# A six-layer local-attention stream on one core: k's projection in halves, and four pieces of work in another place

## The diff under test

Four moves, with the arithmetic left as it is. On TensorE the projection of k for tile d+3 is cut into its two banks: the first is issued between the turned q and the turned k of tile d+1; the second behind the turned k in the even tile, and behind v's projection in the odd one. On ScalarE the squares of k (tile d+2) in the even tile stand behind the emptied context instead of first. On VectorE `normed_k` stands ahead of the diagonal and the row sums instead of behind them; and in the odd tile q's rotated sum stands behind the added stream, the layer norm's scaling and the centring instead of ahead of the summed squares.

```diff
@@ TensorE, pair(u) @@
                         if exists(u, d + 1):
                             turn_q(u, d + 1)
+                        if exists(u, d + 3):
+                            project(u, d + 3, 1, (0,))
+                        if exists(u, d + 1):
                             turn_k(u, d + 1)
+                        if d == 0 and exists(u, d + 3):
+                            project(u, d + 3, 1, (1,))
                         if exists(u, d + 2):
                             project_v(u, d + 2)
-                        if exists(u, d + 3):
-                            project(u, d + 3, 1)
+                        if d == 1 and exists(u, d + 3):
+                            project(u, d + 3, 1, (1,))
@@ ScalarE, pair(u) @@
-                        if exists(u, d + 2):
+                        if d == 1 and exists(u, d + 2):
                             squares(u, d + 2, 1)
...
                         if exists(u, d - 1):
                             turned_out(CT_, u, d - 1, lambda c: ct[:, c, :])
+                        if d == 0 and exists(u, d + 2):
+                            squares(u, d + 2, 1)
                         if exists(u, d):
                             exps(u, d)
@@ VectorE, pair(u) @@
                             row_max(u, d)
+                        if ahead and even:
+                            rotated_q_sum(u, d + 2)
                         if ahead:
-                            rotated_q_sum(u, d + 2)
                             squares_summed(u, d + 2)
...
                         if not even and one is not None:
                             centred(one)
+                        if ahead and not even:
+                            rotated_q_sum(u, d + 2)
...
+                        if ahead:
+                            normed_k(u, d + 2)
                         if var:
                             diagonal(two)
                         if exists(u, d):
                             row_sums(u, d)
                         if ahead:
-                            normed_k(u, d + 2)
                             scaled_q(u, d + 2)
```

## The program it belongs to

```python
for i in range(DEPTH):                       # 6 layers
    x = attn_layer(shift_tokens(x), Wqkv[i], q_scale[i], k_scale[i], Wo[i]) + x
    x = ffn_layer(shift_tokens(x), ln_g[i], ln_b[i], W1[i], b1[i], W2[i], b2[i]) + x

def attn_layer(x, Wqkv, qs, ksc, Wo):        # 16 heads of 64
    q, k, v = split(x @ Wqkv)
    q, k = l2norm(q) * qs, l2norm(k) * ksc
    q = q * cos * scale + rotate_half(q) * sin * scale
    k = k * cos / scale + rotate_half(k) * sin / scale
    return local_attention(q, k, v) @ Wo     # windows of 32, softmax over this and the last

def ffn_layer(x, g, bln, W1, b1, W2, b2):
    xn = (x - mu) / sqrt(var + 1e-5) * g + bln
    a, gate = split(xn @ W1 + b1)
    return a * gelu(gate) @ W2 + b2
```

## The kernel as it stood

| | before |
|---|---|
| median of 3 runs, us | 3607.56 (3605.79 to 3607.59) |
| profiled execution: its time / its span, us | 3609.04 / 3607.2 |
| PE busy, us (share) | 2799.8 (78%) |
| DVE busy | 2911.4 (81%) |
| ACT busy | 2974.2 (82%) |
| POOL busy | 808.5 (22%) |
| DVE max_b waits for PE ps L1301, 1700 to 3550 us | 151.4 us in 50 waits |
| PEld ps L1267 waits for ACT q_tt, same stretch | 44.8 us in 93 waits |
| PEld ps L1259 waits for ACT k_tt, same stretch | 62.1 us in 184 waits |

### One profiled run, no edit

The page is one execution under the profiler, slowest core; times in us unless marked ns, Lnnn a source line. Parts: engine busy times, 40 slices in busy tenths (PEclk is TensorE's granted clock), DMA queues, the critical chain, the costliest instruction groups (busy, mean ns, idle before and its releaser), DMA issues. The chain is left out here.

```text
span 3607.2 us, 109689 instructions
## 1 busy us (share of the span) xinstructions
PE 2799.8 (78%) x41202; PEld 1922.3 (53%) x41203; DVE 2911.4 (81%) x5796; ACT 2974.2 (82%) x5825; POOL 808.5 (22%) x576
## 2 busy tenths in 40 slices
PE   5266666666666666667899999999999999999986
PEld 3044444444444444444566666666666666666664
DVE  5799999999999999967777777777777777777773
ACT  3899999999999999945777778787877778787774
POOL 0000000000000000014443443434343434434340
PEclk7555555555555555568999999999999999999998
DMA  0000000000000000012222222222222222222221
GB/s 22 7 8 8 8 7 8 7 7 7 7 8 8 8 8 8 4 47 54 57 58 70 58 58 72 56 63 54 74 53 59 69 59 64 50 74 54 64 50 35
DMA packets 93508, 134.37 MB, mean 37 GB/s; under 512 B 32512, under 2 KB 34688, under 8 KB 92928
## 3 DMA queue, kind: packets, MB, share of 16 engines
q1 hardware_dynamic: 93312, 131.89, 14.9%
HBM read 20.62 MB, written 1.05 MB: 6 GB/s over the span
## 5 line engine op out<-in xcount | busy, mean ns | idle before, releaser
L371 PE MATMUL ps<-q_stack,k_stack 72*128 72x128 bf16 x2048 | 415.4, 290 | 294.1 <-ACT exps_t_a L438 290.4
L423 ACT ACTIVATE junk_act<-scores,points 128x1024 bf16<-128x1024 f32 x512 | 582.2, 1147 | 34.5 <-DVE points L500 34.4
L371 PEld LDWEIGHTS ps<-q_stack,k_stack 72*128 72x128 bf16 x2048 | 276.2, 136 | 382.4 <-issue 367.0
L1506 ACT ACTIVATE exps_b<-ps,less_max,rnorm_q_scaled 128x64 f32<-128x64 f32 x1536 | 464.1, 440 | 18.8 <-DVE less_max L1666 17.3
L1185 POOL TENSOR_TENSOR k_cos<-k_normed,rotary_scaled 128x1024 f32<-128x1024 f32 x96 | 226.3, 2358 | 897.9 <-PE ps L1267 650.6
L373 PE MATMUL ps<-minus_ident,drops 128*128 128x128 bf16 x2048 | 421.5, 293 | 0.0
L358 PE MATMUL ps<-k_stack,q_stack 72*128 72x512 bf16 x512 | 230.0, 568 | 225.6 <-DVE scores L470 206.1
L1248 PE MATMUL ps<-w_qkv,x_tile 128*128 128x512 f32 x768 | 385.4, 605 | 23.7 <-DMA w_o<-b_wo 17.0
L657 POOL COPY v_head<-v_a 128x64 f32<-128x64 f32 x32 | 7.5, 236 | 1508.4 <-PE ps L386 1478.3
L470 DVE TENSOR_SCALAR_CACHE_REDUCE scores<-ps 128x1024 f32<-128x1024 f32 x256 | 309.8, 1219 | 35.6 <-PE ps L358 34.7
L438 ACT ACTIVATE exps_t_a<-ps 128x512 f32<-128x512 f32 x512 | 279.5, 593 | 38.8 <-PE ps L373 38.8
(11 more groups left out here) (208 smaller groups left out, 6498.5 us busy)
## 6 DMA issues: line engine op xcount, KB each, us to landing
v_windows<-v_tok SPq DMA_DIRECT2D x1536, 64.0 KB, 2.0
w_qkv<-b_wqkv SPq DMA_DIRECT2D x18, 512.0 KB, 3.6
q_stack<-q_parts SPq DMA_DIRECT2D x288, 16.0 KB
k_stack<-k_parts SPq DMA_DIRECT2D x288, 16.0 KB
w_o<-b_wo SPq DMA_DIRECT2D x6, 512.0 KB, 3.6
w<-b_w SPq DMA_DIRECT2D x6, 341.0 KB, 3.1
w<-b_w SPq DMA_DIRECT2D x6, 192.0 KB, 2.9
x<-x_t SPq DMA_DIRECT2D x1, 1024.0 KB, 4.9
```

The costliest lines, as they stand in the source:

```text
L371: nc.tensor.matmul(out, ks[:, n % SLOTS, P * c:P * (c + 1)], qs[:, n % SLOTS, P * j:P * (j + 1)], start=True, stop=False)
L423: nc.scalar.activation(junk_a[:, j % 2, :], S[:, g, j, :], ACT.Sign, bias=at, accum_out=cnt[:, g, k, j:j + 1]).then_inc(s_ct, 1)
L1506: ins = nc.scalar.activation(pe_[:, h, :], ps[:, at:at + 2 * WIN], ACT.Exp, bias=less[:, h:h + 1], scale=rq[:, d % 2, h:h + 1])
```

## Forecast, written ahead of the run

One chain through all engines, with TensorE busy nearly throughout, was taken to bound the kernel, the second tile deciding. v 1.2 us late less 0.5 us back gave 0.7 us a pair, 34 us in all: 3638 us, range 3592 to 3662.

## Timing with the edit

The kernel now needs 1.3% more time.

| | before | after |
|---|---|---|
| median, us | 3607.57 (3605.79 to 3613.61, 4 runs) | 3656.64 (3653.12 to 3658.03, 4 runs) |
| ratio to before, 95% interval | | 1.0131 (1.0116 to 1.0145) |
| span of the profiled execution, us | 3607.2 | 3656.2 |
| mean granted clock, share of full speed | 0.802 | 0.800 |

The account below looks back on a forecast made before the run.

Parts of the forecast that it names:

- The normed k comes too late for k's half, so v's projection starts 1.2 us late: Odd tile: k's first half needs VectorE's normed k of the tile before, putting v at 2635.5 against 2634.28 us.
- TensorE's wait: Odd tile, ahead of k's first half: TensorE, through at 2631.9, waits 1.3 us for the normed k at 2633.2.
- The terms as written: Odd tile: normed k at 2633.2, then half of k (1.0) and turned k (1.15), stated to put v at 2635.5.
- The rotated sum behind the added stream makes the normed k later: Odd tile, VectorE: normed k skips row sums (about 1.4 us), but the rotated sum (1.74 us) now stands behind the added stream.
- The idle time: Odd tile, VectorE: idles 1.5 us ahead of the added stream, which waits for the output projection's end.
- The odd tile's scores come 0.8 us earlier: TensorE: filled waits and the even tile's later squares bring the second tile's scores 0.8 us earlier.
- the filled waits: TensorE, both tiles: half of k's projection fills short waits around the turned k, worth 0.2 to 0.45 us each.
- the moved squares: Even tile, ScalarE: later squares free the emptied context and save TensorE 0.6 us of waiting.
- Its exponentials gain 0.4 us, as ScalarE's emptied context holds them: Odd tile, ScalarE: later v and the used-up idle 0.86 us ahead of the emptied context leave a 0.4 us gain.
- 0.5 us comes back behind v: Odd tile, TensorE: only one half of k remains between v and the MLP, giving back 0.5 us.
- 0.7 us a pair, 34 us, 3638 us: Net loss over 48 pairs of tiles: 0.7 us each, 34 us in all, giving 3638 us; slower at 66%.

## Afterwards

### Why the prediction was right in direction and short by over a third

The main cause of the 49 us is the place of k's first half in the odd tile: between the turned q and the turned k. It may only start when VectorE has normed the k of the tile before it. With the odd tile's k projection put back whole behind v's, and nothing else, the changed kernel went from 3656.6 to 3595.0 us, 13.9 us below the kernel before in the same comparison (3608.9). With that half and the normed k's new place alone, the kernel before went from 3607.0 to 3642.4 us. In the middle of the stream a pair of tiles takes 39.72 us before, 40.53 in the changed kernel and 39.29 with the odd tile's k whole.

Point by point, of what the prediction said:

- **The normed k comes too late for k's half, so v's projection starts 1.2 us late.** Right: v started 1.10 us later in the pair. TensorE's wait was forecast at 1.3 us; it was 0.88 us in the timeline, 31.8 us in 38 waits, as the turned q was through 0.4 us later than forecast and the normed k 0.2 us earlier. (The terms as written put v at 2635.35 and not at 2635.5.)
- **The rotated sum behind the added stream makes the normed k later.** Right, and the second cause: with the sum back in its place alone the kernel took 3624.2 us, 32 us less. It acts through the same wait, which fell from 0.88 to 0.17 us. The idle time was mis-sized: VectorE was to idle 1.5 us ahead of the added stream and idled 0.63, as the summed squares started late, behind a held instruction. That changed nothing behind it, since the added stream waits for the output projection either way: it started 25.0 us into the pair, forecast 25.2, and the normed k ended at 31.3, forecast 31.5.
- **The odd tile's scores come 0.8 us earlier.** They came 1.40 us earlier. In the even tile TensorE went on from the turned q to the next matmuls after 0.93 us instead of 1.34, and from the turned k after 0.88 instead of 1.34: the filled waits gave 0.87 us of it, and the earlier probabilities 0.43 us. These came from the moved squares, which were to save TensorE 0.6 us: its matmuls behind the emptied context came 0.46 us earlier in the pair, their wait down from 0.64 to 0.30 us.
- **Its exponentials gain 0.4 us, as ScalarE's emptied context holds them.** This step failed; they gained 0.10 us. The emptied context ended at 2648.03 and they waited 0.91 us more, for `less_max`, a 128x16 instruction that took 1.73 us since GpSimd was adding. Before, GpSimd's add ended at 2623.95, as `less_max` (2623.78 to 2623.99) was ending. Scores that come 1.4 us earlier moved `less_max` into the add. With GpSimd's wait behind its first product, the add stood 2.2 us earlier against the scores, and `less_max` took 0.27 us. The step that failed costs nothing in a steady pair (40.52 us with the hold gone, 40.53 with it), as v's start hangs on the normed k, and that on the output projection and not on the exponentials.
- **0.5 us comes back behind v.** This term was too large; 0.26 us came back (1.10 to 0.84). By the MLP's first matmuls 0.77 us had come back, and 0.51 of it was lost again by the next scores. The prediction counted TensorE's saved half and left out ScalarE: its table load for gelu stands behind the emptied v, so gelu's start moved with v. It started 1.56 us after the MLP's matmuls, against 1.06.
- **0.7 us a pair, 34 us, 3638 us.** It was 0.81 us a pair, 39 us. Another 5 us the prediction didn't have: at five changes of layer TensorE waited for the load of k's weights. The last 5 us, in the first pairs and at the end, aren't taken apart. The prediction's own sum gives about 3641 us; its 3638 is 3 us below that with no reason given, so the forecast was 30 us for a measured 49.

The hold (`less_max` held while GpSimd adds) is a cause of second rank. Without it alone (GpSimd's wait for the turned k behind its first product) the kernel took 3646.4 us, 10 us less, and none of that in the steady pairs, though the exponentials no longer waited for it: the time went into the wait for the normed k, which rose from 0.88 to 1.58 us. With the rotated sum back as well it took 3609.5 us, 15 us less than with the sum back alone, and 39.40 us a pair for 39.83.

Of the hold, the Trainium skill says the same: SBUF — State Buffer, "Who interferes with whom", has VectorE and GpSimd share one pair of ports under an exclusive lock, where the later one blocks fully, also when a VectorE instruction reads two inputs from SBUF while GpSimd reads there. This case's trace agrees: `less_max` has two SBUF inputs and ends 0.03 us after GpSimd's add. The page also has reductions never contend on this chip, and the 2.27 us of the summed squares next to GpSimd's 0.73 us product, the same as before with GpSimd idle, agrees too.

What stays open: the kernel with the odd tile's half and the normed k's new place (3642.4 us, 1.0101 of before) and the changed kernel with the rotated sum back in its place (3624.2 us, 1.0051) differ in the even tile's halves and the moved squares, so these two together are worth 18 us; neither was run by itself. Nor was a kernel run with the odd tile's k whole and the rotated sum back at once, so what the late sum costs there isn't known. The five waits for weights are read from the trace; they are gone with the odd tile's k whole, but no run took them away alone.

### What to carry to other kernels

A piece of work that fills a short wait on one engine (0.25 us in the odd tile here) has a condition of its own; look up when that condition is met on the engine that meets it before the piece is moved, and do it for each kind of tile, since here such a move lost 35 us in the odd tile, and in the even one, with the squares moved too, it gained 18. A move that stretches the chain to that condition may go unseen as long as nobody waits at its end, so two moves that share a chain must be summed together. And when a step comes earlier, check what it now runs beside.

### What the hardware showed that was not expected

- A VectorE instruction on 128x16 values took 1.73 us instead of 0.18, ending with GpSimd's 128x1024 add. It goes the other way too: with the sum back, VectorE's rotated sum and GpSimd's product (L1200) started together at 2601.59, VectorE's took 1.21 us as when alone, and GpSimd's 1.81 us instead of 0.73.
- Held time is shown as busy time: VectorE was busy 58 us more for the same work, 73 us more in `less_max` and 16 us less in q's rotated sum, and its share of 81% is the same in both pages.
- With GpSimd's first product moved earlier the hold met other instructions: with the sum back as well, q's scaled norm (`rnorm_q_scaled`, 128x16), 0.11 us in the changed kernel, took 1.41 us in an odd tile and 1.08 in an even one.
